# A two-layer interaction network on one core: the last pair block in one rounded pass, and five smaller moves

## The diff under test

The last block's 32 rows are placed three times, on rows 0 to 31, 32 to 63 and 64 to 95. The filter of the block is rounded, and rows 32 to 63 are replaced by what the rounding left; ScalarE rounds the pairs, and VectorE replaces rows 64 to 95 by what that rounding left. One fp32r pass over these rows sums high x high, low x high and high x low. Further: the gathers run 16 rows ahead in place of 10; the ids of the first tile are loaded by themselves; layer 2's filter is split in eight parts, through copies in PSUM banks; the dense part is asked for after gather 23 in place of 26; the sums over a tile's four positions move from VectorE's three reduces in the last group to GpSimd, two additions per tile inside the loop; and the top's first terms of the second half are computed ahead of the first half's second layer, whose terms wait each for its own input.

```diff
-GATHERS, AHEAD = FIELDS // (GROUPS_OF_BT * 2), 10
+GATHERS, AHEAD = FIELDS // (GROUPS_OF_BT * 2), FIELDS // 2
-HALF_FOLD_AFTER = [0, 1, 4]
+LAST_COPIES, LAST_AFTER = 3, 3
+LAST_LOW = slice(2 * FIELDS, 3 * FIELDS)
-DENSE_WANTED = 26
+DENSE_WANTED = 23
...
@@ sync
-            sp.dma_start(ids_all[:, :, :], ids.rearrange("(t p) f -> p t f", p=P)).then_inc(ids_loaded, 16)
+            sp.dma_start(ids_all[:, 0, :], ids[0:P, :]).then_inc(first_ids_loaded, 16)
+            sp.dma_start(ids_all[:, 1:BATCH_TILES, :],
+                         ids[P:BATCH, :].rearrange("(t p) f -> p t f", p=P)).then_inc(ids_loaded, 16)
...
-                sp.dma_start(pairs[0:FIELDS, par, FULL, :],
-                             rows_of_pair(par, DIST * FULL, 0, 1)).then_inc(moved_loaded[par][FULL], 16)
+                sp.dma_start(pairs[0:LAST_COPIES * FIELDS, par, FULL, :],
+                             rows_of_pair(par, DIST * FULL, 0, LAST_COPIES)).then_inc(moved_loaded[par][FULL], 16)
@@ gpsimd
+            def fold_pooled(bt):
+                wide = pooled0_wide[:, bt * COLS:(bt + 1) * COLS]
+                pool.wait_ge(pooled0_added, (bt + 1) * GROUPS_OF_BT + 1)
+                nc.gpsimd.tensor_tensor(wide[:, 0:HALF], wide[:, 0:HALF], wide[:, HALF:COLS],
+                                        ALU.add).then_inc(pooled_folded, 1)
+                pool.wait_ge(pooled_folded, 2 * bt + 1)
+                nc.gpsimd.tensor_tensor(pooled0[:, bt * P:(bt + 1) * P], wide[:, 0:P], wide[:, P:2 * P],
+                                        ALU.add).then_inc(pooled_folded, 1)
...
+                bt, left = n // (GROUPS_OF_BT * DUOS), -(n + 1) % (GROUPS_OF_BT * DUOS)
+                if left == 1:
+                    fold_pooled(bt)
@@ scalar
-            nc.scalar.activation(filter1_high[:, :], filter1_full[:, :], ACT.Copy).then_inc(high_ready, 1)
+            for n, bank in enumerate(all_banks):
+                cols = slice(n * COLS, (n + 1) * COLS)
+                nc.scalar.activation(bank[:, :], filter1_full[:, cols], ACT.Copy).then_inc(full_copied, 1)
+                nc.scalar.activation(filter1_high[:, cols], filter1_full[:, cols], ACT.Copy).then_inc(high_ready, 1)
+            act.wait_ge(filter0_loaded, 16 * PAIR_LOADS)
+            nc.scalar.activation(last_filter[:, :], filter0_sum[:, FULL, :], ACT.Copy).then_inc(last_filter_high, 1)
...
+            def take_last(G, par):
+                act.wait_ge(pairs_ready, pairs_made(G, FULL))
+                if positive(G):
+                    act.wait_ge(block_contracted, G * BLOCKS)
+                nc.scalar.activation(last_pairs[:, :], pairs[:, par, FULL, :], ACT.Copy).then_inc(last_high_ready, 1)
...
+                    if more1 and step == LAST_AFTER:
+                        take_last(G + 1, 1 - par)
@@ vector
-            nc.vector.tensor_tensor(filter1_low[:, :], filter1_full[:, :],
-                                    filter1_high[:, :].bitcast(fp32), ALU.subtract).then_inc(low_ready, 1)
+            for n, bank in enumerate(all_banks):
+                ...
+                nc.vector.tensor_tensor(filter1_low[:, cols], bank[:, :], filter1_high[:, cols].bitcast(fp32),
+                                        ALU.subtract).then_inc(low_ready, 1)
...
+            def last_low(G, par):
+                dve.wait_ge(last_high_ready, G + 1)
+                nc.vector.tensor_tensor(last_pairs[LAST_LOW, :], pairs[LAST_LOW, par, FULL, :],
+                                        last_pairs[LAST_LOW, :].bitcast(fp32), ALU.subtract).then_inc(last_ready, 1)
...
-                    if not more1 and step in HALF_FOLD_AFTER:
-                        ...
-                        fold_pooled(*((0, 2), (2, 4), (4, 8))[n])
+                    if more1 and step == LAST_AFTER:
+                        last_low(G + 1, 1 - par)
@@ tensor
+                if t == FULL:
+                    pe.wait_ge(last_ready, G + 1)
+                    nc.tensor.matmul(maps_sum[:, :], last_filter[:, :], last_pairs[:, :], start=False,
+                                     stop=True).then_inc(block_contracted, 1)
+                    return
...
+            def pooled0_term(n, half, o):
+                pe.wait_ge(pooled_folded, 2 * TILES * (half + 1))
+                nc.tensor.matmul(top_bank(n)[:, :], top1[:, 0, o * P:(o + 1) * P],
+                                 pooled0[:, half * 512:(half + 1) * 512], start=True, stop=False)
...
             for n, (half, layer, o) in enumerate(mlp_steps):
-                elif n == 4:
+                elif n == steps_through(0, 1):
+                    for ahead in range(HID1 // P):
+                        pe.wait_ge(hidden_added, ahead + 1)
+                        pooled0_term(steps_through(0, 2) + ahead, 1, ahead)
                     pe.wait_ge(chain_added, GROUPS * DUOS * V_ADDS)
...
+                if layer == 2:
+                    top_layer2(n, half, o)
+                else:
+                    if half == 0:
+                        pooled0_term(n, half, o)
+                    pooled1_term(n, half, o)
+                if (half, layer, o) == (0, 2, 0):
+                    turn_half(1)
```

More of the change, by code:

```diff
@@ L125, in dlrm_tower @@
         pairs = sb("pairs", [P, 2, BLOCKS, COLS])
+        last_pairs = sb("last_pairs", [P, COLS], fp32r)
+        last_filter = sb("last_filter", [P, MAPS], fp32r)
         maps_high = sb("maps_high", [P, 2, COLS], fp32r)
@@ L163, in dlrm_tower @@
         turned = [spread, maps_sum]
+        all_banks = inner + turned
+        first_ids_loaded = sem("first_ids_loaded")
         ids_loaded = sem("ids_loaded")
@@ L177, in dlrm_tower @@
         filter0_ready = sem("filter0_ready")
+        full_copied = sem("full_copied")
         high_ready = sem("high_ready")
@@ L189, in dlrm_tower @@
         pairs_ready = sem("pairs_ready")
+        last_high_ready = sem("last_high_ready")
+        last_ready = sem("last_ready")
+        last_filter_high = sem("last_filter_high")
+        last_filter_ready = sem("last_filter_ready")
         block_contracted = sem("block_contracted")
@@ L236, in load_pairs @@
                 load(s // DIST, at + i, s, (FIELDS + 1) * i + FIELDS * (s - FIELDS), (FIELDS - 1) * (FIELDS - s))
-            for first, row in ((0, half), (half, half * FIELDS)):
+            for first, row in [(copy * FIELDS + at, row) for copy in range(LAST_COPIES)
+                               for at, row in ((0, half), (half, half * FIELDS))]:
                 src = bass.AP(tensor=filter0.tensor, offset=row * MAPS, ap=[[(FIELDS + 1) * MAPS, half], [1, MAPS]])
                 queue.dma_start(filter0_sum[first:first + half, FULL, :], src).then_inc(filter0_loaded, 16)
-        PAIR_LOADS = 1 + 2 * (FIELDS // 2 - 1) + 2
+        PAIR_LOADS = 1 + 2 * (FIELDS // 2 - 1) + 2 * LAST_COPIES
         mlp_steps = [(half, layer, o) for half in range(2) for layer, outs in ((1, HID1), (2, HID2))
@@ L334, in gather @@
             def gather(bt, f):
+                if bt == 1 and f == 0:
+                    pool.wait_ge(ids_loaded, 16)
                 if bt and f == 0:
@@ L359, in fold_duo @@
                                         ALU.add).then_inc(folded, 1)
-            pool.wait_ge(ids_loaded, 16)
+            def fold_pooled(bt):
[6 more added lines that the diff above has]
+                                        ALU.add).then_inc(pooled_folded, 1)
+            pool.wait_ge(first_ids_loaded, 16)
             rows = [(bt, f) for bt in range(BATCH_TILES) for f in range(FIELDS)]
@@ L485, in _ @@
                 act.dma_start(pairs[:, 1, t, :], rows_of_pair(1, DIST * t, 1, DIST)).then_inc(moved_loaded[1][t], 16)
+            take_last(0, 0)
             take_maps(0, 0)
@@ L504, in _ @@
                                          ACT.Relu, bias=bias2[:, o:o + 1]).then_inc(hidden_ready, 1)
-                if half == 0 and n == steps_through(0, 1) - 1:
+                if n == steps_through(0, 1):
                     copy_half(1)
@@ L516, in _ @@
             nc.vector.memset(top1[:, 2, :], 0.0).then_inc(blanks_ready, 1)
-            for rows in (slice(FIELDS, 2 * FIELDS), slice(2 * FIELDS, P)):
-                nc.vector.memset(pairs[rows, :, FULL, :], 0.0).then_inc(last_blank, 1)
+            nc.vector.memset(pairs[LAST_COPIES * FIELDS:P, :, FULL, :], 0.0).then_inc(last_blank, 1)
             nc.vector.memset(pooled0_wide[:, :], 0.0).then_inc(pooled0_added, 1)
-            dve.wait_ge(high_ready, 1)
-            nc.vector.tensor_tensor(filter1_low[:, :], filter1_full[:, :],
-                                    filter1_high[:, :].bitcast(fp32), ALU.subtract).then_inc(low_ready, 1)
-            dve.wait_ge(low_ready, 1)
+            for n, bank in enumerate(all_banks):
+                cols = slice(n * COLS, (n + 1) * COLS)
+                dve.wait_ge(full_copied, n + 1)
+                dve.wait_ge(high_ready, n + 1)
+                nc.vector.tensor_tensor(filter1_low[:, cols], bank[:, :], filter1_high[:, cols].bitcast(fp32),
```

(64 more changed lines are left out.)

## What the kernel has to compute

```python
# e: (1024, 32 fields, 32 wide), one table row per sample and field
def cin(x0, filters):                     # filters[0]: (32*32, 128), filters[1]: (32*128, 128)
    prev, outs = x0, []
    for W in filters:
        z = einsum('bhd,bmd->bhmd', x0, prev).reshape(b, h * m, d)
        prev = relu(einsum('bpd,pn->bnd', z, W))
        outs.append(prev)
    return concatenate(outs, axis=1).sum(-1)          # (1024, 256)
h = concatenate([cin(e, filters), dense], 1)          # + 16 dense inputs
h = relu(h @ W_top1 + b_top1)                         # 272 -> 512
h = relu(h @ W_top2 + b_top2)                         # 512 -> 256
y = h @ W_top3                                        # 256 -> 1
```

## The kernel as it stood

| | |
|---|---|
| median time | 1829.65 us |
| the profiled execution: time, span of the core | 1833.95 us, 1832.2 us |
| granted TensorE clock | 0.998 |
| TensorE matmul busy | 1773.4 us (97%) |
| VectorE busy | 1468.9 us (80%) |
| GpSimd busy | 1404.7 us (77%) |
| ScalarE busy | 1249.1 us (68%) |
| chain that ended last | PE 91%, POOL 4%, issue 2%, DVE 2% |

### Profiler output for the unedited kernel

One profiled execution on the slowest core, in us unless ns is written; L12 is line 12 of the kernel. 1 busy time (PEld: TensorE's weight loads), 2 busy tenths in 40 slices (PEclk: granted clock), 3 DMA queues, 4 the chain that ended last, 5 costly groups with the idle time before them and its releaser, 6 DMA issues.

```text
span 1832.2 us, 34351 instructions
## 1 busy us (share of the span) xinstructions
PE 1773.4 (97%) x6975; PEld 1302.9 (71%) x6975; DVE 1468.9 (80%) x4710; ACT 1249.1 (68%) x4499; POOL 1404.7 (77%) x775
## 2 busy tenths in 40 slices
PE   0999999999999999999999999999999999999998
PEld 0577777777777777777777777777777777777773
DVE  3688888888888888888888888888888888888892
ACT  1477677667766767767766776776676677677672
POOL 7488787787887888878788788887878877676672
PEclk9999999999999999999999999999999999999999
DMA  4211211221121121122122112112112211111100
GB/s 96 72 49 58 67 55 51 65 61 52 59 69 46 58 69 53 53 66 58 50 63 64 51 57 69 52 55 66 58 50 64 65 49 56 66 52 50 63 1 0
DMA packets 77309, 103.34 MB, mean 56 GB/s; under 512 B 11892, under 2 KB 33652, under 8 KB 77285
## 3 DMA queue, kind: packets, MB, share of 16 engines
q1 hardware_dynamic: 68829, 98.36, 16.1%
q0 software_dynamic: 8192, 4.21, 2.5%
q10 hardware_dynamic: 264, 0.52, 0.1%
HBM read 94.80 MB, written 8.26 MB: 56 GB/s over the span
## 4 chain that ended last, share of the span: by engine, by line
PE 91%; POOL 4%; issue 2%; DVE 2%; DMA 1%; ACT 1%; ACTq 0%; DVEq 0%; POOLq 0%
PE inner L742 25%; PE inner L744 25%; PE inner L743 25%; PE maps_sum L687 14%; POOL embedded L338 2%; PE inner L810 2%; POOL scaled L352 1%; DVE scaled L613 1%; DMA embedded<-in_tbl,ids_all 1%; ACT scaled L449 1%; PE inner L724 0%; PE maps_sum L676 0%; POOL total L358 0%; DVE spread L582 0%; PE inner L734 0%
## 5 line engine op out<-in xcount | busy, mean ns | idle before, releaser
L449 ACT ACTIVATE scaled<-inner,fields 128x128 f32<-128x128 f32 x4096 | 1112.2, 383 | 443.3 <-PE inner L744 419.5
L613 DVE SCALAR_TENSOR_TENSOR scaled<-inner,fields,scaled 128x128 f32<-128x128 f32 x4096 | 1132.3, 343 | 279.9 <-PE inner L744 236.2
L352 POOL TENSOR_TENSOR scaled<-scaled 128x2048 f32<-128x2048 f32 (+2 forms) x384 | 1061.5, 2764 | 313.6 <-DVE scaled L613 257.6
L742 PE MATMUL inner<-filter_high,maps_low 128*128 128x512 f32 x2048 | 894.8, 437 | 6.0 <-ACT scaled L449 2.0
L744 PE MATMUL inner<-filter_high,maps_high 128*128 128x512 f32 x2048 | 811.3, 396 | 0.0
L743 PE MATMUL inner<-filter_low,maps_high 128*128 128x512 f32 x2048 | 810.8, 396 | 0.0
L742 PEld LDWEIGHTS inner<-filter_high,maps_low 128*128 128x128 f32 x2048 | 385.3, 188 | 145.0 <-issue 32.4
L743 PEld LDWEIGHTS inner<-filter_low,maps_high 128*128 128x128 f32 x2048 | 386.6, 189 | 127.3 <-issue 45.2
L744 PEld LDWEIGHTS inner<-filter_high,maps_high 128*128 128x128 f32 x2048 | 385.8, 188 | 93.9
L687 PE MATMUL maps_sum<-pairs,filter_sum 128*128 128x512 f32 x640 | 305.4, 592 | 1.3 <-DVE pairs L556 1.3
L338 POOL DMA_INDIRECT embedded<-in_tbl,ids_all x256 | 248.4, 970 | 72.1 <-issue 47.3
(11 more groups left out here) (61 smaller groups left out, 213.8 us busy)
## 6 DMA issues: line engine op xcount, KB each, us to landing
pairs<-wrapped_fields SPq DMA_DIRECT2D x250, 256.0 KB
repeated<-wrapped_fields SPq DMA_DIRECT2D x63, 256.0 KB
wrapped_fields<-early_t SPq DMA_DIRECT2D x126, 64.0 KB
embedded<-in_tbl,ids_all POOLq DMA_INDIRECT x256
pairs<-wrapped_fields SPq DMA_DIRECT2D x63, 64.0 KB, 11.8
top<-in_W_top SPq DMA_DIRECT2D x2, 256.0 KB, 3.0
top<-in_W_top SPq DMA_DIRECT2D x1, 512.0 KB, 4.7
pairs<-wrapped_fields ACTq DMA_DIRECT2D x2, 256.0 KB
```

The lines of the kernel that those rows point to most:

```text
L352: nc.gpsimd.tensor_tensor(tiles[:, :, 0:width], tiles[:, :, 0:width], tiles[:, :, width:2 * width], ALU.add).then_inc(folded, 1)
L449: last = nc.scalar.activation(scaled[:, duo, a, at:at + MAPS], s_banks[a][:, c * MAPS:(c + 1) * MAPS], ACT.Copy, scale=fields[:, par, j, i ...
L613: nc.vector.scalar_tensor_tensor(out=acc, in0=v_banks[step % 2 * 2 + a][:, c * MAPS:(c + 1) * MAPS], scalar=fields[:, par, duo * 2 + a, h: ...
L742: nc.tensor.matmul(y[:, :], low, filter1_high[:, cols], start=True, stop=False)
```

## Expected

The prediction took TensorE to bound the loop of 64 groups. Its terms summed as 1829.65 - 40 + 2 - 3.7 - 5 - 3 = 1780 us, with a range of 1771 to 1792 us.

## Timing with the edit

Run time went down by 3.0%.

The changed kernel takes 1774.53 us (median of four, 1773.86 to 1776.00) against 1829.43 us for the kernel before (median of four): the ratio is 0.9701, with a 95% interval of 0.9684 to 0.9718, so 54.9 us were gained. The forecast was 1780 us.

A forecast was written before the change was run, and what follows sets the result against it.

The forecast's parts named there:

- The rounded pass saves 0.62 us per group, 40 us: Layer 1's last block on TensorE: a 0.24 us rounded pass replaces 0.86 us of fp32, 40 us less over 64 groups.
- ScalarE and VectorE can catch up: After step 3 of each group: an added copy and subtraction, 0.6 to 0.7 us each, are absorbed during steps 4 and 5.
- The 2 us allowed for such waits: Over the loop: 2 us added because ScalarE's and VectorE's split of the maps has less room before the next group.
- The deeper gathers move nothing, since no group waited for rows: Gathers in the loop: running them further ahead was to change nothing, as no group had waited for rows.
- Startup brings 3.7 us, three gathers of 1.25: Startup: the dense part starts three gathers earlier, 1.25 us each, about 3.7 us less, with first rows still in time.
- The sums' move to GpSimd brings 5 us: End, between TensorE's last fill and the top: three tensor_reduces of an estimated 4.5 us leave VectorE's chain, 5 us less.
- Interleaving brings 3 us: The top: interleaving fills the 1.5 us gap between 1799.8 and 1801.3 us and others like it, 3 us less.

The follow-up runs named there:

- run 10: Not a numbered run: the words say gathers go 10 rows ahead. The changed kernel with gathers 10 ahead in place of 16 took 1809.13 us.

## Review

### Why the forecast held, and where its steps failed

The kernel went from 1829.43 to 1774.53 us. The main cause is a pair of changes that need each other: the last block in one rounded pass, and the gathers 16 rows ahead. With the block alone put back to fp32 the kernel took 1809.8 us, with the gathers alone put back to 10 ahead 1809.1 us, with both put back 1813.3 us. So the pair brings 38.8 us, and neither brings more than 4.2 us without the other. The remaining 16 us come with the other moves, at the start and the end. Undone one by one, they were worth this: the top's new order 7.1 us, the sums over four positions on GpSimd 4.9 us, and the short subtractions with an input in PSUM, in place of one long one from SBUF, 3.7 us.

What the third point below rests on stands in the trace of the kernel before, ScalarE's waits for gathered rows (us in total, times, longest):

```profile
ACT scaled L449 <- DMA embedded<-in_tbl,ids_all: 5.9, 4, 1.7
```

- "The rounded pass saves 0.62 us per group, 40 us": right. The usual period fell from 26.87 to 26.22 us, 0.65 us, 41 us over the groups. Two records of a full fp32 matmul take 0.86 us, the rounded pass 0.235, a ratio of 3.7. The Trainium skill, page "FP8 and Floating Point Precision", section "TensorE Precision Notes", says that true fp32 is four passes; the trace is near that rule, at 3.7.
- "ScalarE and VectorE can catch up": right. The added copy (633 ns) and subtraction (725 ns) raised their shares from 68 to 73% and from 80 to 85%, and no steady group waited for them. The 2 us allowed for such waits were not needed there; the cost came elsewhere. The three copies of the last block's rows make its transfer 192 KB in place of 64, and in the first group, where the pairs' rows are awaited, that lengthened the period from 27.3 to 31.5 us when it was the only thing changed (with fp32 and 10 rows ahead). The measured kernel gives back about as much, 4.9 us against the usual period.
- "The deeper gathers move nothing, since no group waited for rows": wrong, and the largest miss. The trace of before did have such waits, four on ScalarE of 5.9 us in all, and six periods were longer by 3.2 us in all. I had looked at TensorE's waits alone, and there little of it shows: of ScalarE's longest wait, 1.7 us, 0.8 us reached the period and 0.2 us stands as idle time of TensorE. More important, the stacked block takes that reserve away: the group is 0.65 us shorter, and the rows land 1.8 us later beside the larger transfer (5.05 us from the issue to the landing in place of 3.21, with only the transfer's size changed). With the stacked block and 10 rows ahead ScalarE then waits up to 4.5 us, TensorE up to 3.0 us, and behind six of the seven waits the clock falls to half for a while, which is 1.5 us of a boundary's cost. Each of the seven boundaries between batch tiles cost 3.3 to 5.1 us, 32.5 in all; with the group padded to its old length they still cost 23.3 us, and with the larger transfer alone (fp32, 10 rows ahead) 21.3 in place of 1.9. So the transfer is the larger reason and the group's length the smaller. At 16 ahead no group in the loop waits for rows.
- "Startup brings 3.7 us, three gathers of 1.25": right as far as it goes, with 8.7 us measured. It left out 0.8 us for the smaller ids load, and 4.2 us for a gather that had taken 5.15 us beside VectorE's 128x4096 subtraction of two SBUF operands. With the subtraction made in one piece again, and nothing else changed, a gather took 4.46 us and the kernel 3.7 us more.
- "The sums' move to GpSimd brings 5 us": the size is right (4.9 us when it was undone), the reading was not. I took 1776.5 us for the end of TensorE's last fill; it is only where the chain of waits passes to VectorE, and the last pass of a fill starts at 1788.6 us. The three reduces had 8.0 us of VectorE time (2.0, 2.0 and 3.9) and not 4.5. With them put back TensorE's idle time was 1.9 us, and the half clock behind it, from 1741.1 to 1744.5 us, cost an estimated 1.7 us. A fall of the clock was not in the forecast, so that the size came out right is in part luck.
- "Interleaving brings 3 us": too small. With the old order put back alone the kernel took 7.1 us more, 6.0 of them in five idle stretches of TensorE.

The sum came out 5.5 us above the measured time, and its misses have both signs. Against the two traces it left out 5.0 us at the start, 3.8 us at the end (11.8 measured, 8 counted), 3.2 us of waits for rows and 1.3 us in the other periods, and it allowed 2 us that were not needed; against that, the first period gave back 4.9 us. That is 10.4 us, of which 5.2 are left between the medians, as the two traces lie 5.2 us further apart than these; the rest of the 5.5 us is rounding and the median of before, 0.2 us lower than in the forecast. The range held, but not because each step did. That the deeper gathers were in the same change as the stacked block saved the forecast, and this was luck: for the stacked block without them, the same argument would have promised the same 40 us, and it brings about 4.

What stays open: the dense part's earlier start (3.75 us of gathers in the trace) and the smaller ids load were not undone alone. One period near 500 to 600 us is 27.8 to 29.1 us long in all traces but one. In every trace, that one included, GpSimd sits idle for 5.4 to 7.0 us just then, before its 114th gather of 256, whether the gathers run 10 or 16 rows ahead; what holds this gather is not shown.

### What to carry to other kernels

When a kernel is held by one engine, look at the waits of the engines next to it for the reserve that a shorter period will use up: a wait of 1.7 us on ScalarE cost 0.8 us, and one of 4.4 us cost 5. When a change makes a transfer larger, ask what else is in flight on the same DMA engines and who needs it soonest; and judge the parts of a change by undoing them together as well as one by one. In the chain of waits, the point where it passes to another engine is not the end of the first one's work.

### What the runs showed of the hardware

- An indirect gather's issue on GpSimd that starts while a VectorE operation with two SBUF inputs runs is held up until that operation ends: it ended 0.81 to 0.82 us after it, beside operations of 0.63 to 0.69 us (1.06 to 1.43 us for the gather) and of 4.4 us (5.15 and 4.46 us). Once, where the two started 0.03 us apart, it was not held up. Beside operations of 0.69 us with one input in PSUM it stayed at 0.94 us.
- It also went the other way: VectorE's 32x512 subtraction, 0.68 us as a rule, took 3.12 us in the first group, while GpSimd's 4.51 us addition ran.
- Short idle stretches of TensorE can be followed by the lower clock, 1.2 in place of 2.4 GHz, at 0.42 to 0.43 us a pass in place of 0.235. The granted clock was 0.67 over the 5.2 us behind an idle stretch of 4.6 us, 0.66 over the 5 us behind one of 2.9 us, and 0.50 from 1741.1 to 1744.5 us behind one of 1.9 us. It did not fall behind those of 0.7 to 1.5 us in the top; of two of 2.7 us in one trace, one was followed by a fall and one was not.
- Rows of a gather land later when a larger transfer of another queue is in flight: 3.21 us with one of 64 KB and 5.05 us with one of 192 KB.
